# Causal masks added by VectorE inside the row maximum for two of four row blocks, with new placements and orders, in a macaron attention kernel

**Profile.** How to read it: one execution, slowest core, us unless ns; L and a number is a source line. 1 busy time by engine, 2 the same in 40 slices (tenths; PEclk the granted TensorE clock), 3 DMA queues, 4 the chain that set the end, 5 groups by cost and what they waited for, 6 DMA issues and landing times.

```text
span 817.1 us, 25829 instructions
## 1 busy us (share of the span) xinstructions
PE 780.0 (95%) x9897; PEld 565.9 (69%) x9897; DVE 681.6 (83%) x1682; ACT 643.4 (79%) x1389; POOL 652.3 (80%) x758
## 2 busy tenths in 40 slices
...
GB/s 204 22 76 82 112 87 77 135 106 119 27 170 39 129 85 61 137 92 153 28 125 80 119 105 28 170 54 144 68 80 130 80 146 27 140 58 178 40 62 27
DMA packets 97522, 77.69 MB, mean 95 GB/s; under 512 B 71758, under 2 KB 84176, under 8 KB 97400
## 3 DMA queue, kind: packets, MB, share of 16 engines
...
## 4 chain that ended last, share of the span: by engine, by line
PE 69%; POOL 10%; DVE 7%; ACT 6%; issue 5%; SPq 2%; DMA 1%; ACTq 0%; DVEq 0%; POOLq 0%
PE ps L1030 12%; PE ps L1032 11%; PE ps L1031 11%; PE ps L1153 7%; PE ps L1179 7%; PE ps L1180 7%; POOL qkn L832 4%; PE ps L1136 4%; POOL pt_l L807 4%; PE ps L1154 3%; PE ps L1181 3%; ACT qkn L924 2%; DVE qkn L1451 2%; ACT pt L998 1%; DVE negm L1459 1%
## 5 line engine op out<-in xcount | busy, mean ns | idle before, releaser
L807 POOL TENSOR_TENSOR pt_l<-pt 128x512 f16<-128x512 f32 x368 | 320.8, 901 | 47.1 <-ACT pt L998 45.2
L1459 DVE TENSOR_REDUCE negm<-ps 128x1 f16<-128x512 f32 (+3 forms) x512 | 214.5, 483 | 32.2 <-PE ps L1154 31.8
L998 ACT ACTIVATE pt<-ps 128x512 f32<-128x512 f32 (+1 forms) x384 | 175.9, 536 | 31.3 <-PE ps L1181 20.2
L832 POOL TENSOR_TENSOR qkn<-qkn,rs 128x512 f32<-128x512 f32 (+1 forms) x128 | 127.1, 1021 | 34.8 <-ACT rs L935 34.8
L1179 PE MATMUL ps<-qk 128*128 128x512 f16 (+3 forms) x512 | 146.7, 300 | 0.2 <-DMA qk<-nmt 0.2
L1180 PE MATMUL ps<-qk 128*128 128x512 f16 (+3 forms) x512 | 146.5, 299 | 0.0
L1030 PE MATMUL ps<-v_buf,pt 128*128 128x65 f16 x1280 | 129.9, 194 | 1.2 <-ACT pt L998 0.7
L1031 PE MATMUL ps<-v_buf,pt 128*128 128x65 f16 x1280 | 129.9, 194 | 0.0
L1032 PE MATMUL ps<-v_buf,pt_l 128*128 128x65 f16 x1280 | 129.5, 193 | 0.0
L1030 PEld LDWEIGHTS ps<-v_buf,pt 128*128 128x128 bf16 x1280 | 117.9, 98 | 8.3 <-ACT pt L998 1.1
L1153 PE MATMUL ps<-qk 96*128 96x512 f16 (+3 forms) x512 | 117.2, 300 | 4.0 <-DVE zt_l_att L1359 1.0
...
## 6 DMA issues: line engine op xcount, KB each, us to landing
qk<-qkn SPq DMA_DIRECT2D x186, 256.0 KB, 4.0
...
qk<-gtt SPq DMA_DIRECT2D x64, 8.0 KB
qk<-nmt SPq DMA_DIRECT2D x64, 2.0 KB
y_hl<-ytt SPq DMA_TRANSPOSE x63, 3.1
```

The costliest lines, as they stand in the source:

```text
L807: g.tensor_tensor(pt_l[:, h % 2, c], pt[:, h % 2, c], pt_h[:, h % 2, c], ALU.subtract).then_inc(s_pt_l, 1)
L832: g.tensor_tensor(qk, qk, r.unsqueeze(4).broadcast_to([P, len(joint), 2, 2, D]), ALU.mult).then_inc(s_qkn, 1)
L998: a.activation(pt[:, h % 2, c], ps[:, j, 0:width], ACT.Exp).then_inc(s_exp, 1)
L1459: ins = d.tensor_reduce(negm[:, ib, h:h + 1], part.bank(s, i)[:, col:col + (ib + 1) * P], AX.X, ALU.max, negate=True)
```

**Starting point.**

| | before |
|---|---|
| time, median of 3 | 818.69 us |
| profiled execution, its own time | 819.13 us |
| span of its records | 817.1 us |
| TensorE matmul (PE) busy | 780.0 us, 95% |
| VectorE (DVE) busy | 681.6 us, 83% |
| ScalarE (ACT) busy | 643.4 us, 79% |
| GpSimd (POOL) busy | 652.3 us, 80% |
| PE on the chain that ended last | 69% of the span |

**Computes.**

```python
x = x + 0.5 * ffn(layernorm(x))          # adapted two-layer network, 128 -> 512 -> 128, exact gelu
x = x + attn(layernorm(x))
x = x + 0.5 * ffn(layernorm(x))

# attn
q = rmsnorm((x @ Wq).reshape(B, T, H, D), q_rms_w)
k = rmsnorm((x @ Wk).reshape(B, T, H, D), k_rms_w)
v = (x @ Wv).reshape(B, T, H, D)
u_n = u / maximum(norm(u, axis=-1), 1e-6)
gate = softplus(einsum('bthd,hd->bht', k, u_n) / sqrt(D))
bias = -dist[i, j] * softplus(omega) * slopes * gate[j]      # dist = max(i - j, 0)
bias = where(i >= j, bias, -inf)
attn = softmax(q @ k.T / sqrt(D) + bias)
y = (attn @ v).reshape(B, T, H * D) @ Wproj
```

**Patch.**

- `max_scores`: the mask matmul of row blocks 2 and 3 is gone; that of blocks 0 and 1 stays. The mask is kept as a row of 512 float16 values, zero but for the triangle in the last 128 columns.
- `row_maxima`: for blocks 2 and 3 VectorE runs a `tensor_tensor_reduce` (scores plus mask row, written as float16 to `masked`, and the maximum of the sum). Blocks 0 and 1 keep the `tensor_reduce`. Maxima are no longer negated there.
- `take_max_rows` is moved from VectorE to ScalarE, with a scale of -1.
- u is prepared as 16 partitions x 64 (one head each), spread to 128 partitions by two matmuls with ones, and multiplied with the key weights by VectorE; before, GpSimd worked on a copy of 128 partitions x 1024.
- First batch: the key half of the rms division of the first two groups of four heads goes from VectorE back to GpSimd; zeroing `qk1` moves behind the first layernorm and covers all partitions.
- All orders are new; only the beginnings of two are shown.

```diff
     "tensor": {
         "lead": [
-            ("setup", NEXT), ("warm", 0, 6, NEXT), ("zt", "a", NEXT), ("m", "a", NEXT), ("h", "a", NEXT),
-            ("out", "a", NEXT), ("warm", 1, 8, NEXT), ("zt", "att", NEXT), ("qk", 0, 0, NEXT), ("qk", 0, 1, NEXT),
+            ("setup", NEXT), ("zt", "a", NEXT), ("m", "a", NEXT), ("warm", 0, 6, NEXT), ("h", "a", NEXT),
+            ("out", "a", NEXT), ("warm", 1, 8, NEXT), ("warm", 1, 10, NEXT), ("zt", "att", NEXT), ("qk", 0, 0, NEXT),
...
     "gpsimd": {
         "lead": [
-            ("m", "a", NEXT), ("h", "a", NEXT), ("gsq", NEXT), ("gu1", NEXT), ("wvl", NEXT), ("gu2", NEXT),
-            ("wol", NEXT), ("qkn", 0, 0, NEXT), ("qkn", 0, 1, NEXT), ("qkn", 1, 0, NEXT), ("qkn", 1, 1, NEXT),
+            ("clear", NEXT), ("m", "a", NEXT), ("h", "a", NEXT), ("ul", NEXT), ("wol", NEXT), ("wvl", NEXT),
+            ("qkn", 0, 0, NEXT), ("qkn", 0, 1, NEXT), ("qkn", 1, 0, NEXT), ("qkn", 1, 1, NEXT), ("gate", 0, NEXT),
...
+            def clear_rows(part, s, b):
+                pool.wait_ge(s_z["a"], TB)
+                for qd in range(4):
+                    g.memset(qk1[:, :, :, :, :, :].bitcast(F32)[:, qd, :, 1, :, :], 0.0).then_inc(s_q1_zero, 1)
...
             def over_rms(part, s, b, qd, th):
                 pool.wait_ge(s_rs, (b * 4 + qd) * 2 + th + 1)
-                joint = range(1) if b == 0 and qd < 2 else range(2)
                 for t in (2 * th, 2 * th + 1):
...
+            def take_max_rows(part, s, b, qd):
+                part.full(act, s)
...
+                part.taken_by(a.activation(nmt[:, :], part.bank(s)[0:QH, :].bitcast(F16)[:, 0:T], ACT.Copy, scale=-1.0), s)
...
-                        pe.matmul(dst, q1(h)[0:MROW, ib * P:keys], k1(h)[0:MROW, 0:keys], start=True, stop=False)
-                        mm = pe.matmul(dst[:, ib * P:keys], ident16[:, :], causal16[:, :], start=False, stop=True)
+                        by_dve = ib in (2, 3)
+                        mm = pe.matmul(dst, q1(h)[0:MROW, ib * P:keys], k1(h)[0:MROW, 0:keys], start=True, stop=by_dve)
+                        if not by_dve:
+                            mm = pe.matmul(dst[:, ib * P:keys], ident16[:, :], causal_row[:, T - P:T], start=False, stop=True)
...
+            def spread_u(part, s, b):
...
+                for f in range(2):
+                    mm = pe.matmul(ps[:, f, :], ones32[:, :], udiag[:, :, :].rearrange("p h d -> p (h d)")[:, f * 512:(f + 1) * 512],
+                                   start=True, stop=True)
...
-            def maxima(part, s, b, h):
+            def row_maxima(part, s, b, h):
                 for i, blocks in enumerate(((3,), (2, 0), (1,))):
                     part.full(dve, s, i)
                     for ib in blocks:
                         col = 384 if len(blocks) == 2 and ib == 0 else 0
-                        ins = d.tensor_reduce(negm[:, ib, h:h + 1], part.bank(s, i)[:, col:col + (ib + 1) * P], AX.X, ALU.max,
-                                              negate=True)
+                        top = maxima[:, ib, h:h + 1]
+                        if ib in (2, 3):
+                            ins = d.tensor_tensor_reduce(masked[:, part.unit(s, i)[0], col:col + (ib + 1) * P],
+                                                         part.bank(s, i)[:, col:col + (ib + 1) * P], causal_row[:, T - (ib + 1) * P:T],
+                                                         1.0, -3.0e38, ALU.add, ALU.max, top)
+                        else:
+                            ins = d.tensor_reduce(top, part.bank(s, i)[:, col:col + (ib + 1) * P], AX.X, ALU.max)
                     part.taken_by(ins, s, i)
-
-            def take_max_rows(part, s, b, qd):
...
-            def over_rms(part, s, b, qd, th):
-                if b == 0 and qd < 2:
...
-                        d.tensor_tensor(k, k, r.unsqueeze(3).broadcast_to([P, 2, 2, D]), ALU.mult).then_inc(s_kn_dve, 1)
```

More of the change, by code:

```diff
@@ L40 @@
+            ("a", 2, NEXT), ("a", 3, NEXT), ("qk", 2, 1, NEXT), ("qk", 2, 2, NEXT), ("nm", 0, NEXT),
+            ("qk", 2, 3, NEXT), ("a", 4, NEXT), ("a", 5, NEXT), ("qk", 3, 0, NEXT), ("qk", 3, 1, NEXT),
+            ("qk", 3, 2, NEXT), ("a", 6, NEXT), ("s", 0, NEXT), ("a", 7, NEXT), ("qk", 3, 3, NEXT), ("t", 4, NEXT),
+            ("nm", 1, NEXT), ("s", 1, NEXT), ("gl", 1, NEXT), ("v", 1, 0, NEXT), ("pv", 0, NEXT), ("t", 5, NEXT),
+            ("t", 6, NEXT),
         ],
         "first": [
[L42 removed]
@@ L43 @@
[L43 to L47, removed]
@@ L58 @@
-            ("t", 6, NEXT),
+            ("s", 2, THIS), ("gr", 1, THIS), ("t", 7, THIS), ("v", 1, 1, THIS), ("pv", 1, THIS), ("s", 3, THIS),
+            ("a", 8, THIS), ("pv", 2, THIS), ("s", 4, THIS), ("zt", "a", NEXT), ("pv", 3, THIS), ("a", 9, THIS),
+            ("s", 5, THIS), ("m", "a", NEXT), ("s", 6, THIS), ("pv", 4, THIS), ("a", 10, THIS), ("h", "a", NEXT),
+            ("wp", 0, THIS), ("pv", 5, THIS), ("a", 11, THIS), ("out", "a", NEXT), ("nm", 2, THIS),
+            ("v", 1, 2, THIS), ("v", 1, 3, THIS), ("s", 7, THIS), ("a", 12, THIS), ("pv", 6, THIS),
@@ new lines @@
+            ("zt", "att", NEXT), ("a", 13, THIS), ("qk", 0, 0, NEXT), ("qk", 0, 1, NEXT), ("qk", 0, 2, NEXT),
+            ("s", 8, THIS), ("a", 14, THIS), ("qk", 0, 3, NEXT), ("qk", 1, 0, NEXT), ("pv", 7, THIS),
+            ("v", 0, 0, NEXT), ("qk", 1, 1, NEXT), ("qk", 1, 2, NEXT), ("pv", 8, THIS), ("a", 15, THIS),
+            ("s", 9, THIS), ("qk", 1, 3, NEXT), ("t", 0, NEXT), ("nm", 3, THIS), ("s", 10, THIS), ("v", 0, 1, NEXT),
+            ("pv", 9, THIS), ("t", 1, NEXT), ("gl", 0, NEXT), ("wp", 1, THIS), ("v", 0, 2, NEXT), ("s", 11, THIS),
@@ new lines @@
+            ("gr", 0, NEXT), ("t", 2, NEXT), ("s", 12, THIS), ("pv", 10, THIS), ("a", 0, NEXT), ("s", 13, THIS),
+            ("a", 1, NEXT), ("t", 3, NEXT), ("pv", 11, THIS), ("a", 2, NEXT), ("qk", 2, 0, NEXT), ("qk", 2, 1, NEXT),
+            ("qk", 2, 2, NEXT), ("a", 3, NEXT), ("pv", 12, THIS), ("s", 14, THIS), ("a", 4, NEXT), ("v", 0, 3, NEXT),
+            ("qk", 2, 3, NEXT), ("nm", 0, NEXT), ("pv", 13, THIS), ("a", 5, NEXT), ("qk", 3, 0, NEXT),
+            ("qk", 3, 1, NEXT), ("s", 15, THIS), ("a", 6, NEXT), ("qk", 3, 2, NEXT), ("pv", 14, THIS),
@@ L75 @@
[L75 to L79, removed]
+            ("nm", 2, THIS), ("zt", "c", LAST), ("pv", 5, THIS), ("s", 7, THIS), ("pv", 6, THIS), ("a", 12, THIS),
@@ new lines @@
+            ("s", 8, THIS), ("zt", "att", NEXT), ("pv", 7, THIS), ("a", 13, THIS), ("qk", 0, 0, NEXT),
+            ("qk", 0, 1, NEXT), ("s", 9, THIS), ("a", 14, THIS), ("qk", 0, 2, NEXT), ("pv", 8, THIS),
+            ("qk", 0, 3, NEXT), ("a", 15, THIS), ("s", 10, THIS), ("qk", 1, 0, NEXT), ("qk", 1, 1, NEXT),
+            ("qk", 1, 2, NEXT), ("m", "c", LAST), ("pv", 9, THIS), ("qk", 1, 3, NEXT), ("v", 0, 0, NEXT),
+            ("v", 0, 1, NEXT), ("nm", 3, THIS), ("v", 0, 2, NEXT), ("s", 11, THIS), ("gl", 0, NEXT), ("t", 0, NEXT),
@@ new lines @@
+            ("pv", 10, THIS), ("t", 1, NEXT), ("wp", 1, THIS), ("t", 2, NEXT), ("gr", 0, NEXT), ("s", 12, THIS),
+            ("t", 3, NEXT), ("h", "c", LAST), ("pv", 11, THIS), ("a", 0, NEXT), ("s", 13, THIS), ("a", 1, NEXT),
+            ("v", 0, 3, NEXT), ("qk", 2, 0, NEXT), ("qk", 2, 1, NEXT), ("a", 2, NEXT), ("pv", 12, THIS),
+            ("a", 3, NEXT), ("qk", 2, 2, NEXT), ("qk", 2, 3, NEXT), ("s", 14, THIS), ("a", 4, NEXT),
+            ("out", "c", LAST), ("qk", 3, 0, NEXT), ("a", 5, NEXT), ("pv", 13, THIS), ("qk", 3, 1, NEXT),
@@ L103 @@
[L103 to L107, removed]
@@ L108 @@
-            ("qk", 3, 3, NEXT), ("s", 1, NEXT), ("qkn", 3, 1, NEXT), ("v", 1, 0, NEXT), ("t", 4, NEXT),
-            ("gate", 1, NEXT), ("t", 5, NEXT), ("t", 6, NEXT),
+            ("qkn", 0, 0, NEXT), ("qkn", 0, 1, NEXT), ("qk", 1, 0, NEXT), ("qk", 1, 1, NEXT), ("qk", 1, 2, NEXT),
+            ("qk", 1, 3, NEXT), ("v", 0, 0, NEXT), ("t", 0, NEXT), ("qkn", 1, 0, NEXT), ("t", 1, NEXT),
+            ("qkn", 1, 1, NEXT), ("gate", 0, NEXT), ("v", 0, 1, NEXT), ("rows", 0, NEXT), ("v", 0, 2, NEXT),
+            ("v", 0, 3, NEXT), ("t", 2, NEXT), ("t", 3, NEXT), ("rows", 1, NEXT), ("qk", 2, 0, NEXT),
@@ new lines @@
+            ("v", 1, 3, THIS), ("ln1", "att", NEXT), ("ln2", "att", NEXT), ("zt", "att", NEXT), ("s", 7, THIS),
+            ("qk", 0, 0, NEXT), ("qk", 0, 1, NEXT), ("qk", 0, 2, NEXT), ("s", 8, THIS), ("qkn", 0, 0, NEXT),
+            ("qk", 0, 3, NEXT), ("qk", 1, 0, NEXT), ("v", 0, 0, NEXT), ("qkn", 0, 1, NEXT), ("qk", 1, 1, NEXT),
+            ("yt", 3, THIS), ("qk", 1, 2, NEXT), ("s", 9, THIS), ("qk", 1, 3, NEXT), ("qkn", 1, 0, NEXT),
+            ("t", 0, NEXT), ("nm", 3, THIS), ("qkn", 1, 1, NEXT), ("v", 0, 1, NEXT), ("t", 1, NEXT),
@@ new lines @@
+            ("gate", 0, NEXT), ("s", 10, THIS), ("s", 11, THIS), ("v", 0, 2, NEXT), ("t", 2, NEXT), ("yt", 4, THIS),
+            ("s", 12, THIS), ("t", 3, NEXT), ("s", 13, THIS), ("qk", 2, 0, NEXT), ("qk", 2, 1, NEXT),
```

(94 more changed lines are left out.)

324 lines of the change are left out of this document (125 added, 199 removed).

**Predicted.** The prediction took TensorE to bound the long middle, with the engines waiting in turn in the first 60 us. From 818.7 us it took 11 for the middle and 4 for the first 60 us: about 804 us, range 796 to 814.

**Outcome.** Change in run time: -2.3%.

The changed kernel takes 799.75 us (median of 4 runs, 798.89 to 801.33) against 819.04 us before (818.67 to 819.75): a ratio of 0.9766 with a 95% interval of 0.9747 to 0.9784, 19.3 us less. The profiled execution is the slowest of the four (801.33 us).

The account below looks back on a forecast made before the run.

Parts of the forecast that it names:

- The bound in the middle: Long middle: TensorE bounds, busy 99.66 of 100 us; 256 mask matmuls removed at 0.06 us give about 15 us, 14 there.
- Waits: Middle: less slack and a TensorE that asks sooner take back 3 us, as an estimate, leaving 11 us.
- VectorE's price: Row maxima: fused operation costs about the plain 686 ns, or 171 ns more; VectorE goes from 681.6 to 670-713 us.
- The rival: Row maxima: fused operation passes twice over its data, VectorE gains 166 us and becomes the bound, about 860 us; slower: 0.09.
- The first batch: First 60 us: VectorE loses key division, GpSimd large u products, against slower GpSimd divisions and masks; 4 us gained.
- The end: Tail of the kernel: hardly changes.

**Why the prediction was right, with one term too small.**

The forecast was 804 us, with a range of 796 to 814; 799.75 us lies inside, on the fast side. The measured gain of 19.3 us has two main causes: the two mask matmuls per head that left TensorE, worth 12.1 us in the changed kernel, and the first batch's preparation, which no longer keeps VectorE and TensorE waiting, worth 10.3. The new orders from the second batch on, with the copy of the maxima on ScalarE, cost 3.0 us as long as the mask matmuls stay: 10.3 - 3.0 + 12.1 = 19.4. Taken in the other order, with the masks moved under the old lists, the parts are 6.4 + 10.3 + 2.7. The forecast was 15 us, 11 for the masks and 4 for the first batch. It missed 6.3 us in the first batch and priced the orders not at all; that the orders took a part of the miss back was luck.

**The bound in the middle: right.** It was said that TensorE's stream is the limit and that each of 256 matmuls removed is worth the 0.06 us until the next one starts. With all mask matmuls back in the changed kernel it took 811.9 us, so they are worth 12.1 us there (11.5 by the ratios to the kernel before, 0.9906 and 0.9766). Waits were forecast to take 3 us off a yield of 14; 11.5 to 12.1 fit the 11 that were left.

**VectorE's price: right, at the low end.** The fused operation was put between the plain maximum's 686 ns and 171 ns more. It takes 687 ns and a read of 85 ns. In the kernel before, with the fused maximum added and every mask matmul kept, the time was 819.97 us against 819.35, a ratio of 1.0008 (0.9998 to 1.0018): no price that can be told from zero. VectorE's busy time rose by 3.9 us there (681.6 to 685.5), though its reads add up to 21.8 us, so most of a read falls into the time of its neighbours' records. In the changed kernel VectorE is busy for 668.3 us, just under the 670 to 713 that were forecast, and ScalarE gained 11.6 us in place of 15 to 20, though the copy costs it 18.4. The rival, a fused operation that passes twice over its data for about 860 us, did not happen.

**What was not foreseen in the middle: the orders.** Each engine runs a fixed list of steps, and the forecast counted on the same yield whatever the lists. The masks moved alone, with the old lists, gave only 6.4 us (812.8): of 11.3 us of TensorE work that went, 5.4 came back as idle time (37.1 to 42.5 us over the span). From 90 to 750 us it rose from 3.6 to 5.8 us, where the changed kernel has 3.8; the rest of the rise lies ahead of that stretch and behind it. The new lists with the copy on ScalarE cost 3.0 us while the mask matmuls stay (811.9 against 808.9), and gain 2.7 once they go (ratios 0.9799 and 0.9766). The likely reason, argued and not shown by a single wait, is that each set of lists fits one length of TensorE's stream. A rival stays open: with the old lists VectorE also has the copy, and it holds 12% of the chain that ended last once the stream is shorter, against 7% before and after; the copy's engine and the lists were not separated. Each of the two differences is near the width of its interval; executions of like granted clock differ the same way, by 2 to 4 us, without overlap.

**The first batch: the term that was mis-sized.** It was put at 4 us and measured at 10.3: the kernel before with the new preparation and lead order alone took 808.9 us. The forecast counted operations that moved, and missed three things that the trace of before shows. VectorE sat idle for 4.18 us, from about 17 to 21.3 us, until the small constants of q and k had landed behind larger loads, one of them a 512 KB copy of u; the change loads 4 KB of u instead, and the wait is gone. GpSimd's long products with u and a difference of weights, from 21.3 to 32.9 us, ran beside steps of VectorE that TensorE waited for: two subtractions took 1.76 and 2.35 us where one alone takes 0.69, and four normalizations 2.91 us where they take 1.10 now. And the 2.16 us of idle time that this gave TensorE was followed by the lower clock level: matmuls of 128 columns started 0.11 us apart in place of 0.06.

With the new first batch alone the first network's second product ends 4.0 us earlier, 2.2 by the idle time and 1.6 by the clock; the first projection of the attention starts 5.4 us earlier (30.29 in place of 35.69), the first maxima 6.8 and the second batch's load 8.1. How the 10.3 us divide between the loads, GpSimd's neighbourhood and the clock was not measured by runs of their own.

**The end: right.** No change was forecast for it. The stretch from the last load to the seventh of the eight stores took 155.67 us before and 154.46 after. The changed kernel with the old order of the last batch has the same ratio to the kernel before, 0.9765 for 0.9766.
